# A four-stage image kernel on eight cores: centring folded into the dynamic conv's tap weights, spare TensorE products between stages, and a reordered selective scan

### What is the reference?

```python
# layer 0: scan over L = 4096 positions, 256 channels, 16 states
xc = silu(conv1d(xs) + conv_b)
delta = softplus(dt_r @ dt_proj_w.T + dt_proj_b)
hn = exp(delta * A) * hprev + (delta * xc) * B          # delta * xc is "du"
y = einsum(hn, C) + xc * D                              # D: the diagonal product
y = y * silu(zg)
out = y @ out_proj_w.T + x
# layer 2: 5 x 5 depthwise conv with weights computed from the image
dyn = ln(pooled @ w_fc1.T) @ w_fc2.T                    # 25 weights per channel
out = conv_depthwise(x, dyn)
u = out.mean(channels); out = out - u                   # centring
out = out * rsqrt(mean(out ** 2) + 1e-6) * ln2_w + ln2_b
out = gelu(w_expand @ out)                              # 128 -> 512 channels
gx = sqrt(sum(out ** 2)); nx = gx / (gx.mean(channels) + 1e-6)
out = gamma * out * nx + beta + out
out = w_shrink.T @ out + x
```

### What does the change do?

Scan stage: the diagonal product D times the conv output is added in states 5 and 6 of a chunk instead of ahead of the first state; du is made after state 12 instead of 13; the remainder of the B and C rows is taken ahead of the scans of state 6 and does not wait for the rank rows. TensorE gets spare products, which nobody reads, ahead of the first real product and behind it, and at the end of the stage.

Dynamic conv: TensorE's seven taps use the centring matrix times the tap weight instead of the identity times it, and are summed in the same PSUM bank to which the centring product then adds the centred VectorE taps, so VectorE joins nothing. There are five banks for it. The power -1/2 is spread by one product of a matrix of ones with a block diagonal that GpSimd (for the last two units VectorE) makes, instead of four products with a broadcast column. Variances of a tile are taken in one instruction. ScalarE squares both units before it copies them, and does half of a tile's sums of squares after the next tile's squares. Spare products stand around the product that makes the factors. The attention gets two spare products behind its first statistics product.

```diff
-        SILU_AT, SILU_GATE_AT, BC_AT, HIGH_AT, REMAINDER_AT, MIDDLE_AT, LOW_AT = 2, 3, 4, 5, 5, 6, 6
+        SILU_AT, SILU_GATE_AT, BC_AT, HIGH_AT, REMAINDER_AT, MIDDLE_AT, LOW_AT = 2, 3, 4, 5, 6, 6, 6
-        SOFTPLUS_AT, LOG_AT, DELTA_AT, DU_AT = 8, 9, 10, 13
+        SOFTPLUS_AT, LOG_AT, DELTA_AT, DU_AT = 8, 9, 10, 12
+        SKIP_AT = (5, 6)
...
+            def stay_busy(columns):
+                pe.matmul(slots[:, 0, 0, 0:columns], weighted[:, 0, 0, 0:128], weighted[:, 0, 0, 0:columns], start=True,
+                          stop=True)
+
+            pe.wait_ge(idle_data, 1)
+            stay_busy(384)
+            stay_busy(384)
             pe.wait_ge(weights_in, 16 * 2)
             pe.matmul(front_ps[:, 0, :], proj_sb[:, :], inT[:, :], start=True, stop=True).then_inc(setup_ps, 1)
+            stay_busy(T)
+            stay_busy(T)
...
-                    pe.wait_ge(conv_ready, k * DT + dt + 1)
-                    pe.matmul(y_ps[:, dt, :], diag_D[:, dt, :], conv_out[:, k % 2, dt, :], start=True, stop=False)
                 pe.wait_ge(weighted_ready, s + 1)
-                pe.matmul(y_ps[:, dt, :], ident_sb[:, :], weighted[:, n % 2, dt, :], start=False,
+                pe.matmul(y_ps[:, dt, :], ident_sb[:, :], weighted[:, n % 2, dt, :], start=n == 0,
                           stop=n == STATES - 1).then_inc(summed, 1)
+
+            def add_skip(k, dt):
+                pe.wait_ge(conv_ready, k * DT + dt + 1)
+                pe.matmul(y_ps[:, dt, :], diag_D[:, dt, :], conv_out[:, k % 2, dt, :], start=False, stop=False)
...
+                        for dt in range(DT):
+                            if n == SKIP_AT[dt]:
+                                add_skip(k, dt)
...
             project(BATCH * CHUNKS - 1, True)
+            for _ in range(ROWS):
+                stay_busy(T)
...
-                dve.wait_ge(rank_ready, k + 1)
                 dve.tensor_tensor(front_ps[0:DTR, 0, :], front_ps[0:DTR, 0, :], bc_parts[:, par, :],
                                   ALU.subtract).then_inc(remainder_ready, 1)
...
+                        if n == REMAINDER_AT and not final:
+                            take_remainder(k + 1, 1 - par)
                         for dt in range(DT):
                             dve.wait_ge(decay_ready, s * DT + dt + 1)
...
-                act.activation(diag[:, k, :], ident_sb[:, :], ACT.Copy, scale=dyn[:, k:k + 1]).then_inc(diag_ready, 1)
+                act.activation(tap_weights[:, k, :], centre_sb[:, :], ACT.Copy,
+                               scale=dyn[:, k:k + 1]).then_inc(weights_made, 1)
...
+            for i in range(TILES):
+                take_centred(i)
+                if i:
+                    for m in range(MT // 2, MT):
+                        sum_squares(i - 1, m)
...
+            def conv(v):
+
+                i, half = divmod(v, 2)
+                if v >= NORM_BANKS:
+                    pe.wait_ge(normed_ready, v - NORM_BANKS + 1)
...
+                    pe.matmul(norm_ps[:, v % NORM_BANKS, :], tap_weights[:, k, :], xpad[:, r0:r0 + ROWS // 2, dx:dx + SIDE],
+                              start=k == 0, stop=False)
...
+                pe.matmul(norm_ps[:, v % NORM_BANKS, :], centre_sb[:, :], acc[:, i % 2, half * H:(half + 1) * H], start=False,
                           stop=True).then_inc(centred_ps, 1)
...
-                for j in range(BLOCKS):
-                    last = pe.matmul(norm_ps[:, half, j * 128:(j + 1) * 128], rstd[:, half, j:j + 1].broadcast_to([128, 128]),
-                                     ident_sb[:, :], start=True, stop=True)
-                last.then_inc(rstd_ps, 1)
...
+                pe.matmul(norm_ps[:, v % NORM_BANKS, :], ones[:, :], rstd_diag[v % 2],
+                          start=True, stop=True).then_inc(rstd_ps, 1)
...
+                v = 2 * i
+                centre(v)
+                centre(v + 1)
+                variance(v)
+                variance(v + 1)
+                if v + 4 < UNITS:
+                    conv(v + 4)
+                spread(v)
+                spread(v + 1)
+                expand(v)
+                expand(v + 1)
+                if v + 5 < UNITS:
+                    conv(v + 5)
...
+            for _ in range(3):
+                stay_busy()
             pe.wait_ge(gx_ready, 1)
...
+            stay_busy()
+            stay_busy()
             pe.wait_ge(factors_ready, 1)
...
+            take_variances(TILES - 1)
+            for v in range(UNITS - 2, UNITS):
+                dve.wait_ge(rstd_ready, v + 1)
+                dve.wait_ge(rstd_ps, v - 1)
+                spread_rstd(dve, v)
...
             pe.matmul(o_ps[:, 0:2 * CHUNKS], group_sb[:, :], x_sums[:, :, :].rearrange("p a c -> p (a c)"), start=True,
                       stop=True).then_inc(stat_ps, 1)
+            for _ in range(2):
+                pe.matmul(s_ps[:, 2, :], swapT_sb[:, :], sin_sb[:, 0:T], start=True, stop=True)
```

More of the change, by code:

```diff
@@ L571, in front_step @@
             def front_step(k, par, n):
-                if n == REMAINDER_AT:
-                    take_remainder(k, par)
                 if n == LOW_AT:
                     take_low(k, par)
-            for n in range(STATES):
-                front_step(0, 0, n)
+            take_remainder(0, 0)
+            take_low(0, 0)
             begin_first_chunk()
@@ L945, in dynamic_conv_phase @@
     DVE_TAPS = K * K - PE_TAPS
[L947 to L951, removed]
+    VARIANCE_AT, NORMALIZE_AT = 7, (12, 13)
+    NORM_BANKS = 5
     OUTS = L // H
@@ L1056, in _, with sum_squares @@
                         act.wait_ge(var_done, v - 1)
-                    act.activation(squared[:, half, :], norm_ps[:, half, :], ACT.Square).then_inc(squared_ready, 1)
+                    act.activation(squared[:, half, :], norm_ps[:, v % NORM_BANKS, :], ACT.Square).then_inc(squared_ready, 1)
+                for half in range(2):
+                    v = 2 * i + half
                     if v >= 2:
                         act.wait_ge(normed_ready, v - 1)
-                    act.activation(centred[:, half, :], norm_ps[:, half, :], ACT.Copy).then_inc(centred_ready, 1)
+                    act.activation(centred[:, half, :], norm_ps[:, v % NORM_BANKS, :], ACT.Copy).then_inc(centred_ready, 1)
+            def sum_squares(i, m):
+                act.wait_ge(gelu_done, (i + 1) * 2 * MT)
+                if i or m:
+                    act.wait_ge(sum_done, i * MT + m)
+                act.activation(square_scratch[:, :], gelu[:, m, i * N:(i + 1) * N], ACT.Square,
+                               accum_out=sums[:, m, i:i + 1]).then_inc(sum_done, 1)
+            for i in range(TILES):
[3 more added lines that the diff above has]
+                        sum_squares(i - 1, m)
                 for half in range(2):
@@ L1068, in _ @@
                 if i + 1 < TILES:
[L1070 to L1075, removed]
+                    for m in range(MT // 2):
+                        sum_squares(i, m)
             act.wait_ge(shift_ready, 1)
@@ L1098, in _ @@
             for m in range(MT):
-                pe.matmul(var_ps[:, 1, m:m + 1], expT[:, m * 128:(m + 1) * 128], l2b[:, :], start=True, stop=True)
+                pe.matmul(exp_ps[:, 0, m:m + 1], expT[:, m * 128:(m + 1) * 128], l2b[:, :], start=True, stop=True)
             for m in range(MT):
-                last = pe.matmul(var_ps[:, 1, MT:MT + 1], shrT[:, m, :], beta[:, m:m + 1], start=m == 0, stop=m == MT - 1)
+                last = pe.matmul(exp_ps[:, 0, MT:MT + 1], shrT[:, m, :], beta[:, m:m + 1], start=m == 0, stop=m == MT - 1)
@@ L1102, in _ @@
             last.then_inc(setup_ps, 1)
-            def conv(i, half):
-                if i and half == 0:
-                    pe.wait_ge(tap_done, joined(i - 1))
+            def conv(v):
+                i, half = divmod(v, 2)
+                if v >= NORM_BANKS:
+                    pe.wait_ge(normed_ready, v - NORM_BANKS + 1)
                 for k in range(PE_TAPS):
-                    if i == 0 and half == 0:
-                        pe.wait_ge(diag_ready, k + 1)
+                    if v == 0:
+                        pe.wait_ge(weights_made, k + 1)
@@ L1121, in centre, with variance @@
+            def centre(v):
+                i, half = divmod(v, 2)
+                pe.wait_ge(tap_done, (i + 1) * DVE_TAPS)
+                pe.matmul(norm_ps[:, v % NORM_BANKS, :], centre_sb[:, :], acc[:, i % 2, half * H:(half + 1) * H], start=False,
                           stop=True).then_inc(centred_ps, 1)
-            def variance(i, half):
-                v = 2 * i + half
+            def variance(v):
                 pe.wait_ge(squared_ready, v + 1)
-                if v >= 2:
-                    pe.wait_ge(var_ready, v - 1)
+                if v >= 2 and v % 2 == 0:
+                    pe.wait_ge(var_ready, v)
+                c0 = v % 2 * BLOCKS
@@ L1149, in expand, with stay_busy @@
                         pe.wait_ge(gelu_done, u - 1)
```

(44 more changed lines are left out.)

104 lines of the change are left out of this document (48 added, 56 removed).

### Where does the old version spend its time?

One profiled execution on the slowest core, in us unless ns is written; L12 is line 12 of the kernel. 1 busy time (PEld: TensorE's weight loads), 2 busy tenths in 40 slices (PEclk: granted clock), 3 DMA queues, 4 the chain that ended last, 5 costly groups with the idle time before them and its releaser, 6 DMA issues. The chain is left out here.

```text
span 1193.4 us, 16586 instructions; the slowest of 8 cores (1183.0 to 1193.4 us)
## 1 busy us (share of the span) xinstructions
PE 1033.4 (87%) x6006; PEld 516.1 (43%) x6006; DVE 961.3 (81%) x964; ACT 699.5 (59%) x1210; POOL 476.7 (40%) x262
## 2 busy tenths in 40 slices
PE   5897989787888877769996898877899999999997
PEld 2333433333333322237774444433445555555553
DVE  0898989899999999925665888536999999999990
ACT  5654545465555562326661144514569989899896
POOL 0597888899999899910000111001500000000000
PEclk9887879999999999889997897888989999999998
DMA  5232333333333343312338200000600000000000
GB/s 144 73 106 74 99 98 99 92 104 98 99 98 106 100 108 96 90 47 36 38 46 179 79 1 1 0 1 2 150 9 2 2 10 1 2 10 2 10 2 10
DMA packets 62299, 69.26 MB, mean 58 GB/s; under 512 B 34748, under 2 KB 37513, under 8 KB 61577
## 3 DMA queue, kind: packets, MB, share of 16 engines
q1 hardware_dynamic: 61578, 68.07, 22.0%
q10 hardware_dynamic: 640, 0.13, 0.1%
HBM read 57.69 MB, written 3.67 MB: 51 GB/s over the span
## 5 line engine op out<-in xcount | busy, mean ns | idle before, releaser
L256 POOL TENSOR_TENSOR mb_weighted<-mb_states,mb_c_row 128x1024 f32<-128x1024 f32 x128 | 300.3, 2355 | 53.3 <-PE mb_y L466 40.3
L1834 DVE TENSOR_REDUCE at_unit_max<-at_shared 128x1 f32<-128x1024 f32 x256 | 294.8, 1215 | 9.7 <-PE at_shared L1707 8.9
L466 PE MATMUL mb_y<-mb_weighted,mb_ident 128*128 128x512 f32 x512 | 268.5, 648 | 31.1 <-POOL mb_weighted L256 30.8
L1625 ACT ACTIVATE at_probs<-at_scores 128x512 f16<-128x512 f32 x512 | 274.9, 605 | 18.4 <-PE at_scores L1735 11.5
L614 DVE TENSOR_TENSOR_SCAN mb_states<-mb_decay,mb_states,mb_slots 128x512 f32<-128x512 f32 x154 | 189.5, 1268 | 7.3 <-issue 0.4
L1735 PE MATMUL at_scores<-at_q_stack,at_k_stack 97*128 97x512 f16 x512 | 184.6, 383 | 0.1
L466 PEld LDWEIGHTS mb_y<-mb_weighted,mb_ident 128*128 128x128 f32 x512 | 99.9, 203 | 163.1 <-issue 93.8
L1746 PEld LDWEIGHTS at_out<-at_v_stack,at_probs 128*128 128x128 f16 x2048 | 115.9, 97 | 101.5 <-ACT at_probs L1625 31.0
L1707 PE MATMUL at_shared<-at_k_stack,at_q_stack 96*128 96x512 f16 x512 | 155.5, 385 | 3.0 <-DVE at_unit_max L1834 2.2
L341 ACT ACTIVATE mb_slots<-mb_delta,mb_A 128x512 f32<-128x512 f32 x80 | 52.1, 682 | 175.8 <-DVE mb_states L614 175.7
L1746 PE MATMUL at_out<-at_v_stack,at_probs 128*128 128x65 f16 x2048 | 143.6, 193 | 5.0 <-ACT at_summed L1632 4.3
(11 more groups left out here) (222 smaller groups left out, 1216.7 us busy)
## 6 DMA issues: line engine op xcount, KB each, us to landing
mb_c_row<-bc_rows SPq DMA_DIRECT2D x128, 256.0 KB, 3.3
mb_b_row<-bc_rows SPq DMA_DIRECT2D x40, 256.0 KB, 3.5
at_k_stack<-at_k_parts SPq DMA_DIRECT2D x24, 128.0 KB, 2.4
x<-fr_outbuf SPq DMA_DIRECT2D x16, 128.0 KB, 2.7
dk_xpad<-x SPq DMA_DIRECT2D x16, 128.0 KB
ak_sin<-in_sin_table SPq DMA_DIRECT2D x1, 2048.0 KB, 9.6
ak_cos<-in_cos_table SPq DMA_DIRECT2D x1, 2048.0 KB, 15.9
image<-mb_outbuf SPq DMA_DIRECT2D x120, 16.0 KB, 2.7
```

The source lines that it names most:

```text
L256: pool.tensor_tensor(weighted[:, n % 2, :, :], states[:, :, n, :], c_sb[:, s % C_ROWS:s % C_ROWS + 1, :].broadcast_to([128, DT, T]), ALU.m ...
L466: pe.matmul(y_ps[:, dt, :], ident_sb[:, :], weighted[:, n % 2, dt, :], start=False, stop=n == STATES - 1).then_inc(summed, 1)
L1625: last = act.activation(probs[:, g % PROBS, j * T:(j + 1) * T], bank, ACT.Exp)
L1834: dve.tensor_reduce(unit_max[:, blk % 2, q_tile, span:span + 1], shared[:, bank, :], AX.X, ALU.max).then_inc(freed[bank], 1)
```

### What were the times without the change?

| what | value |
|---|---|
| median of the runs (lowest to highest) | 1196.34 us (1196.04 to 1268.56) |
| profiled execution | 1195.24 us, span of its slowest core 1193.4 us |
| busy: TensorE, VectorE, ScalarE, GpSimd | 1033.4, 961.3, 699.5, 476.7 us |
| scan of one state half, 128x512 (VectorE) | 1268 ns each, 224 of them |
| state times C, 128x1024 (GpSimd) | 2355 ns each, 128 of them |
| one conv tap, 128x1024 (VectorE, dynamic conv) | 1284 ns each |
| conv product of the dynamic conv, 128x512 f32 (TensorE) | 652 ns a record, two records to a product, 112 records |

### Faster or slower?

Run time went down by 1.3%.

Against the kernel before the changed kernel took 0.9872 of its time (95% interval 0.9831 to 0.9913). Some executions of both kernels were disturbed on one die; they are in the medians and not in the ratio.

What follows compares the result with a forecast made beforehand. VectorE was taken to set the pace in the scan stage. Gains 7 + 2 + 1 + 5 + 3 + 3 + 1 = 22 us, less 4 for overlaps, gave 1178 us, range 1167 to 1191.

Steps and rivals of the forecast that it cites:

- The starting term: Whole kernel: the 1196.34 us of the kernel before, from which 22 us less 4 was taken to give 1178 us.
- the 4 us for overlaps: Whole kernel: 4 us taken back from the 22 us sum of gains, for overlaps.
- Scan, remainder: Scan stage: early remainder without the rank-row wait cuts VectorE's wait, 9.2 us in seven chunks; 7 us taken.
- Scan, diagonal product: Scan chunk start: moving the products shortens GpSimd's 40.3 us wait for the sums; GpSimd has slack, so 2 us.
- The fear that the moved product would delay the row fills in mid chunk: Scan, part of the strongest contrary case: seam work only moves into mid chunk, delaying row fills; case total about 1201 us.
- Spare products at the start: Start of the kernel: the spare products should bring about 1 us.
- Dynamic conv, taps: Dynamic conv: two joins of 1.22 us each and part of the waits leave VectorE; 5 us taken.
- as full as feared: Dynamic conv: TensorE's work fills about 25 us of a 25 to 27 us tile; VectorE might wait at each variance.
- Dynamic conv, last tile: Last tile: squares no longer wait behind the previous tile's sums, within a 7.53 us wait; 3 us gain.
- Shrink and attention: Ahead of shrink and attention's projections: spares fill idle where the granted clock was 0.86 and 0.66; 3 and 1 us.
- The fear that spares would hold up the product behind them: Shrink and attention projections: spares can also hold up the product behind them, so only 3 and 1 us were taken.

Runs made afterwards that it cites:

- the chip of four experiments: Chip where the changed kernel ran with remainder back, diagonal product back, no spare products, or gap filled; the kernel before took 1209.46 us at best there.

### Why was the prediction right and wrong?

**The main cause.** The change takes 20.5 us from a core that keeps its clock (1183.0 to 1162.5 us, stage by stage), 22.7 us by the medians of many cores. Half of it, 10.2 us, is the scan stage, where VectorE sets the pace and waits 10.3 instead of 18.4 us. That half hangs on two edits together. With the remainder subtraction alone put back behind its wait for the rank rows the stage was 5.9 us longer, with the diagonal product alone put back at the start of a chunk 9.8 us, and in three settled chunks either one took away the whole gain (173.5 and 174.0 us, against 173.5 us before and 170.2 us changed). A further 6.1 us are VectorE's taps in the dynamic conv, and 4.5 us are the shrinking products and the attention's projections, in front of which the spare products keep TensorE at work: without any of them these two stages were back at 34.3 and 34.5 us.

**The kernel's time: 1178 us forecast, in a range of 1167 to 1191 us. The starting term failed.** The forecast took 22 us, less 4, off 1196.34 us, as if every core kept its clock in every execution. On the cores that did the gain was 22.7 us, so the 4 us for overlaps were not needed. But the time is that of the slowest core, and in most executions that is one with a stretch at 0.81 of the clock. In the two first traces it was 10 us (before) and 26 us (changed) behind the best. The 1196.34 us were a median of three executions; over 14 the kernel before had 1207.26 us, and the ratio of 0.9872 makes 1191.8 us of that, just beyond the range. The ratio itself is near the forecast's (1178 / 1196.34 = 0.985), and the median of 1188.48 us lies inside the range near its upper end. The range's width was drawn from the terms of the change alone, while which cores get the stretches moves either kernel by as much as the change does. On the chip with eleven executions of the kernel before, those in which no core was under 0.925 took 1192 to 1201 us, and those with cores at 0.906 to 0.911 took 1205 to 1209 us. That the change brings the stretches on was tested and is not so there: 20% of the cores were under 0.92 before and 21% after.

**Scan, remainder: 7 us forecast.** About right: 5.9 us of the stage when it alone was undone, 1.1 us in each settled chunk. The reading (a wait on the engine that paces, in front of work that can stand elsewhere) held.

**Scan, diagonal product: 2 us forecast.** Wrong as a step, though the sum of both came out (9 forecast, 10.2 measured), by luck. It was priced by GpSimd's wait for the sums, and GpSimd has slack. The price was on another path: the product stands between two row fills on TensorE (the products that give VectorE its next row of B), and at the chunk's start VectorE waits for them, 19.1 to 20.1 us in the stage against 7.4 to 8.8 us. The two edits were added as if independent. With only one of them undone the stage took 469.5 us (remainder late) and 473.4 us (diagonal first) against 471.6 and 472.7 us before (taken on another occasion, so the settled chunks above weigh more), so either alone would have brought 2 us or nothing. The fear that the moved product would delay the row fills in mid chunk did not come true: on core 0 VectorE waited 7.1 us for them in the stage, 8.9 us before.

**Du a state sooner** stood in no term. It brought nothing: with du late the stage took 453.3 us against 454.4 us, 1 us less.

**Spare products at the start: 1 us forecast.** Right in size. From the first conv product to the first scan it was 25.3 us before, 23.6 us changed and 24.7 us without the spares.

**Dynamic conv, taps: 5 us forecast, 6.1 us measured.** The size is right. TensorE was as full as feared (busy for 25.4 of 26 us in the third tile's stretch), the centring of the second and third tile came 7 to 8 us after the last tap, and yet VectorE waited only 1.75 and 0.59 us, since it has eight taps to do before it needs the variance. The step missed a cost, though. The gain is all in VectorE's waits, which fell from 8.7 to 2.5 us in this stretch. Its work did not fall (98.8 us against 98.9): the joins, 2.4 us, are gone, but six taps beside GpSimd's making of the diagonal matrices took 1.94 us instead of 1.28, 3.9 us more in all.

**Dynamic conv, last tile: 3 us less forecast, 2.0 us more measured.** The term of the sum that was furthest off. The squares do not come sooner: they start 5.7 us after the last tap, where they had started 4.9 us after it. ScalarE now puts only two of the four sums of squares ahead of them, but TensorE had idled 3.72 us in the third tile while GpSimd made the diagonal, and its granted clock was at half from 714.1 to 724.3 us, so the expansions, the GELUs and the two sums all ended later. Then both variances are taken together and the spreading waits for a diagonal matrix to be made, so from the squares to the first normalising multiplication it is 7.6 instead of 6.2 us. With the gap filled with spare products the squares started 3.9 us after the last tap and the stretch became about 1.4 us shorter; the clock was at half again some 8 us after the last tap, and the last expansions fell into it. The Trainium skill ("TensorE: Matmul & The Clock Gate", What's actually happening) has it that half the clock is TensorE's resting state and activity releases it; the 2.08 us of the spreading product after the idle against 1.02 us with the gap filled agree.

**Shrink and attention: 3 and 1 us forecast, 2.0 and 2.5 us measured.** About right in sum (4 against 4.5 us; 3.5 us on the cores where the second is 1.5 us), and right in mechanism: the granted clock, at half at the start of the shrink before (768.0 to 774.8 us on core 5), was full there afterwards. The fear that spares would hold up the product behind them came true by at most 0.2 us ahead of the projections.

### What carries over to other kernels?

When an engine that paces has several short waits in a row, price a move by running the order forward on paper, not by adding up waits: a wait taken away is handed to the next late partner, and two edits can be worth 8 us of a stage together and 2 us or nothing each. Fill idle time of TensorE ahead of a serial stage with spare products only where the gap is real and the product behind is not held up, and look for the gap that a rewrite itself opens (here 3.72 us while GpSimd made a matrix). Look at the durations of the neighbours too when work moves to another engine: the matrices on GpSimd made six of VectorE's taps longer. Compare cores of like granted clock before you compare kernels, and see that a slow stretch covers the same part of the stage in both. Where cores differ by 10 to 26 us for reasons of their own, put that into the range of a forecast, and take its starting time from more than three executions.

### What did the runs show of the hardware?

Besides full and half clock (2.4 and 1.2 GHz) the rows show a steady granted clock of 0.81 for long stretches, beginning and ending together on pairs of cores (0 and 1, 2 and 3, and so on). In the kernel before's trace cores 0 and 1 had it from 35 to 194 us and no other core did. In the changed kernel's first trace six cores had it from about 16 to 175 us, and cores 2 and 3 again from 507 to 637 us. On the chip of four experiments it also came late in the scan, in the shrink and in the attention. In one execution of the changed kernel no core had it. With it TensorE was busy throughout on core 3 from 520 to 620 us and did 1170 records of products where core 5, at 0.96, did 1253. It cost about 7 us in the scan stage, where VectorE sets the pace, and 17 us in the resampling, where TensorE does.

The Trainium skill ("TensorE: Matmul & The Clock Gate", Seeing it yourself) describes a peak-current limit that takes a whole die to 13/16 of the clock, 0.81, once a third core of it does dense products, for as long as the load lasts. The level agrees. The extent does not: here it held cores 0 and 1 but not 2 and 3 of the same die (35 to 194 us before), or 2 and 3 but not 0 and 1 (507 to 637 us, changed), and it ended at 173 to 194 us while the products of the scan went on; the measurement decides.

A multiply-and-add of VectorE (128x1024, float32) took 1.94 us instead of 1.28 where it started 0.4 us into a 128x512 tensor-tensor product on GpSimd, six times on each of the 56 cores traced with the diagonal matrices. No other tap of that kind took over 1.29 us, and none did in the kernel before.
